# Discarded matmuls in TensorE's pauses, own PSUM banks for the transposed tokens, and the router inside the first expert

## The chip, the cores and the metric

One Trainium2 chip, all eight NeuronCores of it (two dies of four). Each core runs the same program on its own 4 of the 32 sequences, with the whole weights; no data goes between cores. The metric is the device time of the slowest core in microseconds.

## The reference

Two decoder layers with norms behind each sublayer. What matters here is the feed-forward part of layer 0, which holds an attention of its own and a mixture of eight experts.

```python
# x: (32, 64, 256); ctx: (32, 64, 64)
x = _layernorm(x + _L0_attn_ref(x, ...))          # elu(q)+1, elu(k)+1 linear attention, 16 heads
x = _layernorm(x + _L0_xattn_ref(x, ctx, ctx, ...))  # rms norms, rotation, causal softmax, 16 q heads on 4 kv
x = _layernorm(x + _L0_ffn_ref(x, ...))
x = _layernorm(x + _L1_attn_ref(x, ...))          # 32 heads in 8 groups, no mask
x = _layernorm(x + _L1_xattn_ref(x, ctx, ...))    # latent attention, weights folded ahead
x = _layernorm(x + _L1_ffn_ref(x, ...))           # ternary weights, 8-bit tokens

def _L0_ffn_ref(x, Wq, Wk, Wv, Wo, w_ln1, w_ln2, Wr, Wg, Wu, Wd):
    ...                                            # causal self-attention of rmsnorm(x) * w_ln1
    x = residual + h @ Wo.T
    xn = _rmsnorm(x, w_ln2)
    logits = xn @ Wr.T                             # 8 experts
    top_logits, top_idx = top_k(logits, 2); probs = softmax(top_logits)
    cw = zeros.at[token, top_idx].add(probs)
    y_e = (silu(xn @ Wg[e].T) * (xn @ Wu[e].T)) @ Wd[e].T      # all tokens, all 8 experts
    return x + sum_e cw[:, e] * y_e
```

## The kernel before

A core has 256 tokens: two **pairs** of sequences, 128 tokens each, which fill the partitions. The program is written out by hand, engine by engine, with semaphores between the engines: what stands first in an engine's list runs first. The sublayers follow each other:

1. `lin_*`: linear attention.
2. `soft_*(cross)`: causal attention on the context.
3. `soft_*(causal_self)` (kind "self0"): attention of the layer-0 feed-forward part, then the router.
4. `moe_*`: the eight experts.
5. `norm_*`: the norm behind them.
6. `soft_*(grouped)` (kind "self1"), with the folding of the latent weights between its steps.
7. `query_*` and `soft_*(latent)`: latent attention.
8. `ffn_*`: the ternary feed-forward part.

**The attentions.** `soft_pe`, `soft_act`, `soft_dve` and `soft_pool` each hand a list of stages with lags to `run`: in step t the stages run in list order, each on unit t minus its lag. A unit is a pair, and in "self1" half a pair (`upp` = 2, so a pair has two units, a = 0 and 1). TensorE's stages are `scores`, `project_values`, `turn` (transpose the exponentials), `values`, `turn_heads`, `project_out`, `turn_x` (transpose the normed tokens for the next projection, `pe_transpose_x`) and `project`. ScalarE takes the exponentials and copies (`act_copy_xt` L305), VectorE maximum (L1053), subtraction, head division, residual and norm, and GpSimd the inverse roots (L236, L271). PSUM has eight banks, `ps[:, 0..7]`.

**Fillers.** `keep_warm(bank, n)` issues n bf16 matmuls of 128x512 whose result nobody reads; the kernel has 64 of them in some of its pauses (L729). The causal mask is added by matmuls of the same form (L799).

**Exact products.** The experts' and the latent parts' matmuls take f32 operands in two parts, a rounded high part and the rest, and sum three products. A weight of 3072 columns is split in three pieces: ScalarE copies the high part (`split_high_act` L1472), VectorE or GpSimd subtracts for the low part (`split_low` L1477). `w_high`, `w_low` and `w_low_pool` count the pieces. Before, piece (expert 0, 0) and (0, 1) are split ahead, and (0, 2) and all of expert 1 during expert 0.

**The experts.** `moe_pe` runs gate_up of expert e (four quarters m of 12 matmuls, L1369), then down of expert e - 1 (24 matmuls, L1384), so the order is gate 0, gate 1, down 0, gate 2, down 1, and so on. For each quarter ScalarE takes Silu (L1416), VectorE the product (L1440), ScalarE its high part (L1421) and VectorE its low part (L1443). gate_up(e) waits for the splits of expert e. The next expert but one is loaded when both low-part counters say that the raw buffer is free.

**The router.** Before, each pair's transposes (L293) go to one PSUM bank, 5; ScalarE copies them to `xe`, TensorE multiplies with the router's weights (L920, 8 columns), ScalarE copies the logits (L1022), and only then may the next pair's transposes use the bank. GpSimd splits `xe` in two parts (L319, L321). VectorE then picks the two best experts and their shares (`route_dve`, L1316 to L1340) with ScalarE's exponential between (L1345), before its work on expert 0.

```python
                for kc in range(KC):
                    mm = pe.matmul(ps[:, 5, 0:E], xe[:, slot, kc], early.f_r[:, kc * E:(kc + 1) * E], start=kc == 0, stop=kc == 1)
                mm.then_inc(s.routed.sem, 1)
```

Other lines named below: L744 transposes the rotated queries of the cross attention, L755 projects queries and keys, L905 is an output projection, L1797 the absolute sum of a ternary weight, L983 an exponential, L1804 the sum over partitions of the ternary sums, L276 the scaling by the inverse root, L254 GpSimd's residual add, L1530 the transposes of the norm behind the experts, L1686 the query's first matmuls, L1739 their rotation on VectorE.

## Time and profile before

| | us |
|---|---|
| median of 3 runs | 308.93 (308.57 to 309.06) |
| the profiled execution's own time | 308.0 |
| its span, slowest core (core 0) | 306.2 |
| spans of the eight cores | 302.3 to 306.2 |
| busy: TensorE matmul, VectorE, ScalarE, GpSimd | 243.1, 195.4, 130.7, 104.1 |
| granted TensorE clock, mean of core 0 | 0.935 |

The page cuts the span into 40 slices of 7.7 us. A digit of the row PEclk is the granted clock of a slice in tenths, 9 standing for 90% or more. Full speed is 2.4 GHz; the other level seen is half of it. A row of the timeline gives the start, the duration of what it merges, the engine, line and shapes, and in brackets the idle time before it and what ended it. An f32 matmul has two records, one of the experts' rounded type has one.

### The profile page before, as it was taken

Reading aid. Unit: us, or ns where it says so; the run is one execution under the profiler, and the core shown is the slowest. Engines: PE = TensorE matmul, PEld = TensorE weight load, DVE = VectorE, ACT = ScalarE, POOL = GpSimd, SP = SyncE. Lnnn points to the kernel's source line nnn. Section 1 sums busy time; section 2 is a strip of 40 time slices with the busy share of each in tenths; the row PEclk is TensorE's granted clock in tenths of the full one; section 3 lists DMA queues with packets and bytes.
Section 4 is the critical chain, followed back from the end, with each engine's and each line's share of the span. In section 5 each row is a group of like instructions: output and inputs, shape, how many; then the busy total and the mean of one; then the engine's idle time right before and its main releaser. Section 6 shows DMA issues by size and latency. Waiting matters only on the chain.

```text
span 306.2 us, 4978 instructions; the slowest of 8 cores (302.3 to 306.2 us)
## 1 busy us (share of the span) xinstructions
PE 243.1 (79%) x1938; PEld 203.0 (66%) x1946; DVE 195.4 (64%) x383; ACT 130.7 (43%) x271; POOL 104.1 (34%) x96
## 2 busy tenths in 40 slices
PE   0476279499686999899999579899939999959883
PEld 0334127386486998889889467657829998837652
DVE  0077663767338697978887346787636888485753
ACT  0241153427245666567453154854624333234340
POOL 1071000210439783565443231200954766001100
PEclk9999789879859799999999889999978999999998
DMA  6999700000005235524992592000000000000001
GB/s 164 301 351 311 272 15 0 2 0 3 0 0 187 87 142 207 184 74 156 287 308 95 179 334 103 3 2 0 2 0 2 0 2 1 2 0 3 0 0 34
DMA packets 4007, 29.20 MB, mean 95 GB/s; under 512 B 656, under 2 KB 1424, under 8 KB 2192
## 3 DMA queue, kind: packets, MB, share of 16 engines
q1 hardware_dynamic: 3984, 28.89, 28.4%
q8 instruction: 15, 0.25, 0.3%
q14 instruction: 8, 0.07, 0.1%
HBM read 28.62 MB, written 0.26 MB: 94 GB/s over the span
## 4 chain that ended last, share of the span: by engine, by line
PE 42%; DVE 26%; ACT 9%; issue 8%; DMA 7%; SPq 6%; POOL 2%; POOLq 0%; DVEq 0%; ACTq 0%
PE ps L1369 9%; DMA big<-in_ffn 7%; DVE big_r L1443 5%; SPq L2013 4%; PE ps L905 4%; PE ps L755 3%; DVE work L1739 3%; PE ps L1384 3%; PE ps L866 2%; PE ps L1686 2%; PE ps L1579 2%; PE ps L1585 2%; DVE work L1440 2%; DVE mid_r L1477 2%; PE ps L729 2%
## 5 line engine op out<-in xcount | busy, mean ns | idle before, releaser
L1369 PE MATMUL ps<-big_r,mid_r 128*128 128x256 f32 x384 | 52.8, 300 | 7.2 <-DVE mid_r L1477 6.3
L1369 PEld LDWEIGHTS ps<-big_r,mid_r 128*128 128x128 f32 x384 | 50.7, 207 | 9.1 <-DVE mid_r L1477 7.5
L1477 POOL TENSOR_TENSOR mid_r<-big,mid_r 128x1024 fp32r<-128x1024 f32 x15 | 36.8, 2467 | 9.9 <-ACT mid_r L1472 9.9
L236 POOL TENSOR_TENSOR stat<-stat,tables 128x2 f32<-128x2 f32 (+1 forms) x10 | 6.7, 673 | 95.2 <-DVE stat L229 61.3
L1443 DVE TENSOR_TENSOR big_r<-work,big_r 128x256 fp32r<-128x256 f32 x32 | 38.0, 1191 | 0.9 <-ACT big_r L1421 0.2
L1472 ACT ACTIVATE mid_r<-big 128x1024 fp32r<-128x1024 f32 x24 | 25.2, 1051 | 0.3 <-DMA big<-in_experts 0.3
L1384 PE MATMUL ps<-mid_r,big_r 128*128 128x256 f32 x192 | 24.2, 283 | 0.0
L1384 PEld LDWEIGHTS ps<-mid_r,big_r 128*128 128x128 f32 x192 | 23.6, 192 | 0.0
L1755 POOL TENSOR_TENSOR work<-work 128x512 f32<-128x512 f32 x12 | 19.3, 1605 | 9.5 <-DVE work L1739 9.3
L1440 DVE TENSOR_TENSOR work<-work,ps 128x256 f32<-128x256 f32 x32 | 13.3, 417 | 14.1 <-ACT work L1416 10.7
L1421 ACT ACTIVATE big_r<-work 128x256 fp32r<-128x256 f32 x32 | 13.3, 414 | 19.1 <-DVE work L1440 18.9
L1739 DVE TENSOR_TENSOR work<-ps,tables 128x512 f32<-128x512 f32 x24 | 15.5, 686 | 6.8 <-PE ps L1686 6.0
L1686 PE MATMUL ps<-x_high,mid_r 128*128 128x256 f32 x96 | 16.9, 296 | 1.1 <-DVE XT_r L312 1.1
L1053 DVE TENSOR_REDUCE scores_max<-ps 128x16 f32<-128x1024 f32 x10 | 12.2, 1221 | 7.4 <-PE ps L810 3.9
L1416 ACT ACTIVATE work<-ps 128x256 f32<-128x256 f32 x32 | 12.1, 378 | 10.2 <-PE ps L1369 9.7
L1629 DVE TENSOR_TENSOR mid_r<-ps,mid_r 128x384 fp32r<-128x384 f32 x16 | 8.7, 555 | 12.0 <-ACT mid_r L1615 11.5
L729 PE MATMUL ps<-causal,ident_bf 128*128 128x512 bf16 x58 | 15.2, 380 | 0.5 <-issue 0.2
L1686 PEld LDWEIGHTS ps<-x_high,mid_r 128*128 128x128 f32 x96 | 14.3, 204 | 1.5 <-issue 1.5
L1579 PE MATMUL ps<-big 128*128 128x192 f32 x64 | 13.0, 348 | 2.7 <-DVE mid_r L1629 2.7
L983 ACT ACTIVATE work<-work 128x1024 f32<-128x1024 f32 x10 | 10.5, 1054 | 9.1 <-DVE work L1060 9.1
L827 PEld LDWEIGHTS ps<-tables,work 128*128 128x128 f32 x80 | 8.9, 141 | 7.8 <-ACT work L983 3.5
L827 PE MATMUL ps<-tables,work 128*128 128x128 f32 x80 | 10.7, 277 | 4.1 <-ACT work L983 2.2
(233 smaller groups left out, 480.0 us busy)
## 6 DMA issues: line engine op xcount, KB each, us to landing
big<-in_experts SPq DMA_DIRECT2D x8, 1536.0 KB, 7.9
big<-in_latent SPq DMA_DIRECT2D x2, 2048.0 KB, 15.8
big<-in_latent SPq DMA_DIRECT2D x1, 2560.0 KB, 11.0
big<-in_ffn SPq DMA_DIRECT2D x1, 2048.0 KB, 21.3
big<-in_early SPq DMA_DIRECT2D x1, 1544.0 KB, 16.6
big<-in_latent SPq DMA_DIRECT2D x1, 1536.0 KB, 9.8
small<-in_small SPq DMA_DIRECT2D x1, 964.5 KB, 11.9
big<-in_early SPq DMA_DIRECT2D x1, 768.0 KB, 6.8
```

Source lines behind the costliest of these rows:

```text
L729: nc.tensor.matmul(ps[:, bank, :], ident_bf[:, :], causal[:, :], start=True, stop=True)
L827: mm = pe.transpose(ps[:, 2 + half, n * P:(n + 1) * P], sd[:, us, (4 * half + n) * P:(4 * half + n + 1) * P], T.ident)
L1369: mm = pe.matmul(ps[:, 2 * n + m % 2, 0:GT], w[:, kc * I + m * P:kc * I + (m + 1) * P], x_parts[:, b, kc, c * GT:(c + 1) * GT], start=y + ...
L1384: mm = pe.matmul(ps[:, 4 + t, 0:D], hidden[:, us, a, m, t * P:(t + 1) * P], expert[slot][b].down[:, m * D:(m + 1) * D], start=m + y == 0, ...
L1440: dve.tensor_tensor(h_full[:, m % 2], silu[:, m % 2], ps[:, 2 + m % 2, 0:GT], ALU.mult).then_inc(moe.h.sem, 1)
L1443: dve.tensor_tensor(hidden[:, us, 1, m - 1], h_full[:, (m - 1) % 2], hidden[:, us, 0, m - 1].bitcast(F32), ALU.subtract).then_inc(moe.h_lo ...
L1472: nc.scalar.activation(piece_of(w_parts[e % 2][:, 0], n), piece_of(raw[e % 2], n), ACT.Copy).then_inc(moe.w_high.sem, 1)
L1477: eng.tensor_tensor(piece_of(w_parts[e % 2][:, 1], n), piece_of(raw[e % 2], n), piece_of(w_parts[e % 2][:, 0], n).bitcast(F32), ALU.subtra ...
L1579: mm = pe.matmul(bank[:, kc * QC:(kc + 1) * QC], lw.wq[:, at0 * D + kc * P:at0 * D + (kc + 1) * P], lw.wkcq[:, at0 * QC:(at0 + 1) * QC], s ...
L1686: mm = pe.matmul(ps[:, 2 * t + x, 0:GT], fold_q[:, a, kc, at0:at0 + P], (x_high, XT_r)[b][:, kc, bass.ds(i * GT, GT)], start=y + kc == 0, ...
L1739: ins = dve.tensor_tensor(turned[:, t, 2 * n:2 * n + 2].rearrange("p x (b s) -> p x b s", s=S), halves_in, table, ALU.mult)
L1755: pool.tensor_tensor(turned[:, b, 0::2], turned[:, b, 0::2], turned[:, b, 1::2], ALU.add).then_inc(qry.add.sem, 1)
```

## The change

- `keep_warm` in more places, 81 matmuls in all: 18 and 2 ahead of the two query transposes of "cross"; 3 ahead of its `turn_x` and 2 ahead of the transposes of its second pair; 3 ahead of each `turn_x` of "self0"; 4 ahead of the experts; 12 and 2 around the norm's transposes; 6, 22 and 4 from the last output projection of "self1" to the query.
- The transposes of the last pair of "cross" go behind the first pair's projection in "self0".
- The transposed tokens of "self0" get PSUM banks 4, 3 and 5 for themselves. ScalarE writes their high part straight from PSUM, VectorE the low part (`dve_store_low_xt`), and ScalarE's copies for the router come after that. In "self1" each pair has a bank, and pair 0's transposes come one step earlier.
- The router's matmuls of both pairs come behind the first quarter of expert 0, its steps on VectorE between that expert's quarters, and its exponential becomes a power on GpSimd.
- All of expert 1's pieces and (0, 2) are split in "self0": high parts on ScalarE, low parts on GpSimd, which also takes (0, 1) from VectorE. VectorE's rotation of the context and piece (0, 0) go between the two key spreads. GpSimd's residual adds go behind its inverse roots; the second absolute sum on ScalarE goes between the copies of the turned heads.

TensorE, end of the cross attention (`ps` is PSUM, `big` the weights, `XT` the transposed tokens, `causal` with `ident_bf` a filler or the mask). Before:

```order
L905 MATMUL ps<-big,work 128x256 x2
L293 MATMUL ps<-tables,work 128x128 x4
L755 MATMUL ps<-XT,big 128x128 x16
L799 MATMUL ps<-causal,ident_bf 128x512 x2
```

With the change:

```order
L921 MATMUL ps<-big,work 128x256 x2
L739 MATMUL ps<-causal,ident_bf 128x512 x3
L296 MATMUL ps<-tables,work 128x128 x2
L769 MATMUL ps<-XT,big 128x128 x8
L739 MATMUL ps<-causal,ident_bf 128x512 x2
L296 MATMUL ps<-tables,work 128x128 x2
L769 MATMUL ps<-XT,big 128x128 x8
L813 MATMUL ps<-causal,ident_bf 128x512 x2
```

The transposes of the second pair and three and two fillers stand between the halves of the projection, which was one block.

TensorE, end of the self-attention of layer 0 up to expert 1 (`tst` holds the ternary sums, `big_r` and `mid_r` tokens and expert weights). Before:

```order
L905 MATMUL ps<-big,work 128x256 x2
L293 MATMUL ps<-tables,work 128x128 x2
L920 MATMUL ps<-big,work 128x8 x2
L293 MATMUL ps<-tables,work 128x128 x2
L920 MATMUL ps<-big,work 128x8 x2
L1804 MATMUL ps<-tst,ones 128x2
L1369 MATMUL ps<-big_r,mid_r 128x256 x96
L1384 MATMUL ps<-mid_r,big_r 128x256 x24
```

With the change:

```order
L921 MATMUL ps<-big,work 128x256 x2
L739 MATMUL ps<-causal,ident_bf 128x512 x3
L296 MATMUL ps<-tables,work 128x128 x2
L739 MATMUL ps<-causal,ident_bf 128x512 x3
L296 MATMUL ps<-tables,work 128x128 x2
L1889 MATMUL ps<-tst,ones 128x2
L739 MATMUL ps<-causal,ident_bf 128x512 x4
L1438 MATMUL ps<-big_r,mid_r 128x256 x12
L1407 MATMUL ps<-big,work 128x8 x4
L1438 MATMUL ps<-big_r,mid_r 128x256 x84
L1455 MATMUL ps<-mid_r,big_r 128x256 x24
```

Both router blocks are gone from between the transposes; one of four matmuls stands behind the first quarter.

GpSimd, from the clearing of the value buffer to the experts (`stat` the inverse roots, `X` the tokens, `mid_r` the low parts of weights). Before:

```order
L254 TENSOR_TENSOR X<-X,work 128x256
L271 TENSOR_TENSOR stat<-stat,tables 128x1
L254 TENSOR_TENSOR X<-X,work 128x256
L271 TENSOR_TENSOR stat<-stat,tables 128x1
L319 CAST big_r<-work 128x2x128
L321 TENSOR_TENSOR big_r<-work,big_r 128x2x128
L319 CAST big_r<-work 128x2x128
L321 TENSOR_TENSOR big_r<-work,big_r 128x2x128
L699 COPY work<-ctx_tok 128x128 x2
L1487 COPY cwe<-cw 128x2
L1477 TENSOR_TENSOR mid_r<-big,mid_r 128x1024 x2
```

With the change:

```order
L1558 TENSOR_TENSOR mid_r<-big,mid_r 128x1024 x5
L273 TENSOR_TENSOR stat<-stat,tables 128x1 x2
L256 TENSOR_TENSOR X<-X,work 128x256 x2
L709 COPY work<-ctx_tok 128x128 x2
L1565 TENSOR_TENSOR share<-tst,share 128x2
L1570 COPY cwe<-cw 128x2
L1904 TENSOR_SCALAR big<-big,tst 128x2048
L1570 COPY cwe<-cw 128x2
L1558 TENSOR_TENSOR mid_r<-big,mid_r 128x1024
```

Five splits stand ahead of the inverse roots, the token splits are gone, and the roots come ahead of the adds.

The diff, its core:

```diff
-        XT_BANK = {"cross": 2, "self1": 6}
+        def xt_bank(L, p, kc):
+            return (4, (3, 5)[kc])[p] if L.kind == "self0" else 2 if L.kind == "cross" else p
...
 pe_transpose_x:
-            wait_freed(nc.tensor, L.s.xe, unit, 1)
+            if not L.router:
+                wait_freed(nc.tensor, L.s.xe, unit, 1)
-            if L.router:
-                wait_freed(nc.tensor, L.s.lg, unit, 1)
             if L.kind == "self1":
-                wait_freed(nc.tensor, fold.x_low, unit, 1)
+                wait_done(nc.tensor, L.s.subbed, 2 * PAIRS - 1)
...
+        def act_copy_router_xt(L, unit):
+            wait_done(nc.scalar, L.s.xt_stored, unit)
+            for kc in range(KC):
+                a = nc.scalar.activation(xe[:, unit, kc, :], ps[:, xt_bank(L, unit, kc), kc * P:(kc + 1) * P], ACT.Copy,
+                                         scale=L.xt_scale[:, kc:kc + 1])
+            a.then_inc(L.s.xe.sem, 1)
...
-        def pool_store_xt(L, unit, slot, pair):
+        def dve_store_low_xt(L, unit):
+            for kc in range(KC):
+                nc.vector.wait_ge(L.s.x_high.sem, L.s.x_high.base + (KC + kc + 1 if unit else KC))
+                own = slice(unit * P, (unit + 1) * P)
+                ins = nc.vector.scalar_tensor_tensor(out=x_parts[:, 1, kc, own], in0=ps[...], scalar=L.xt_scale[:, kc:kc + 1],
+                                                     in1=x_parts[:, 0, kc, own].bitcast(F32), op0=ALU.mult, op1=ALU.subtract)
+            ins.then_inc(L.s.xt_stored.sem, 1)
...
-            turn_x = turn + 3
+            turn_x = turn + (2 if kind == "self1" else 3)
...
 soft_pe, project:
                 if L.kind == "cross":
+                    keep_warm(5, 2 if p else 18)
                     wait_done(pe, s.xq, p)
...
                 if L.kind == "self0":
+                    if p == PAIRS - 1:
+                        keep_warm(2, 2)
+                        pe_transpose_x(cross, p, slot)
                     wait_done(pe, cross.s.xe, p)
...
 soft_pe, project_out:
+                    if L.kind == "self1" and p == PAIRS - 1:
+                        keep_warm(3, 6)
                     wait_done(pe, s.avT, u)
...
 soft_pe, turn_x:
+                if L.kind == "cross":
+                    if p == PAIRS - 1:
+                        return
+                    keep_warm(3, 3)
+                if L.kind == "self0":
+                    keep_warm(2, 3)
+                if L.kind == "self1" and p == PAIRS - 1:
+                    keep_warm(3, 11)
                 if a == L.upp - 1:
                     pe_transpose_x(L, p, slot)
-            def route(i, k):
...
 soft_act:
+            def split_ahead(i, k):
+                if k == 0:
+                    split_high_act(0, 2)
+                    split_high_act(1, 0)
+                else:
+                    act.wait_ge(fold.kv.sem, 4)
+                    split_high_act(1, 1)
+                    split_high_act(1, 2)
...
             if L.kind == "self0":
-                stages += [(lambda i, k: k or ternary_sum_act(1), g.project)]
+                stages += [(lambda i, k: k or ternary_sum_act(1), g.out)]
+                stages += [(copy_last_xt, g.project)]
+                stages += [(split_ahead, g.project)]
...
 soft_dve, spread_k:
+                if p == 0:
+                    dve.wait_ge(cross.s.vbd.sem, PAIRS)
+                    rotate_kv_dve()
+                    split_low(dve, moe.w_low, 0, 0)
...
 soft_pool:
+            if L.kind == "self0":
+                pool.wait_ge(fold.kv.sem, 4)
+                pool.wait_ge(moe.w_low.sem, 1)
+                split_low(pool, moe.w_low, 0, 1)
+                split_low(pool, moe.w_low_pool, 0, 2)
+                split_low(pool, moe.w_low_pool, 1, 0)
+                split_low(pool, moe.w_low, 1, 1)
+                split_low(pool, moe.w_low_pool, 1, 2)
...
-                stages += [(post(lambda p, slot: pool_store_x(L, p, slot, p)), g.out)]
+                stages += [(post(lambda p, slot: pool_store_x(L, p, slot, p)), g.out + 2)]
...
+        def route_pe():
+            for p in range(PAIRS):
+                wait_done(pe, s.xe, p)
+                for kc in range(KC):
+                    mm = pe.matmul(ps[:, 6, p * E:(p + 1) * E], xe[:, p, kc], early.f_r[:, kc * E:(kc + 1) * E], ...)
+            mm.then_inc(s.routed.sem, 1)
...
 moe_pe, gate_up:
+                    if u + m == 0:
+                        route_pe()
...
 split_piece:
-            elif m < PIECES and e + 1 < E:
+            elif 0 < m < PIECES and 1 <= e < E - 1:
...
 moe_dve, gated:
+                    if u == 0:
+                        if m == 1:
+                            route_top_dve(0)
+                            route_top_dve(1)
+                            route_gap_dve()
+                        if m == 2:
+                            route_shares_dve()
+                        if m == 3:
+                            route_weights_dve()
-                    if m == 2 and e + 1 < E:
+                    if m == 2 and 1 <= e < E - 1:
...
 moe_pool:
+            pool.wait_ge(moe.gap.sem, 1)
+            pool.tensor_tensor(share[:, 0], tst[:, 9:10].broadcast_to([P, PAIRS]), share[:, 0], ALU.pow).then_inc(moe.ex.sem, 1)
...
 norm_pe:
+            keep_warm(1, 12)
...
 query_pe, make:
                 if k == 0:
+                    keep_warm(5, 4)
...
 block.tensor:
             ternary_total_pe()
-            wait_sublayer(pe, causal_self)
+            keep_warm(1, 4)
+            wait_done(pe, causal_self.s.xt_stored, PAIRS - 1)
             moe_pe()
...
             latent_keys_pe()
+            keep_warm(1, 2)
...
 block.vector:
-            dve.wait_ge(cross.s.vbd.sem, PAIRS)
-            rotate_kv_dve()
-            for n in range(2):
-                split_low(dve, moe.w_low, 0, n)
```

## Rows read from the trace of the kernel before

**Rows 1.** the page's clock row, the list of cores, and two stretches.
```profile
PEclk9999789879859799999999889999978999999998
...
core 0: 306.2 us, clock 0.935
...
core 0: us, PE busy (x) PEld busy (x) DVE busy (x) ACT busy (x) POOL busy (x), PEclk, DMA share, GB/s
82.00:92.40 10.40, 8.88 (x39) 8.36 (x40) 3.19 (x21) 4.34 (x11) 4.72 (x9) 0.51 0.00 0
103.00:174.00 71.00, 62.73 (x505) 60.64 (x504) 56.85 (x83) 39.16 (x75) 34.96 (x21) 1.00 0.52 177
```

**Rows 2.** chain of waits to 46 us (start us, us, what).
```profile
20.51 21.29 DMA big<-in_ffn
41.82 2.00 ACT up_q L1797 x2
...
44.77 0.96 ACT work L983
```

**Rows 3.** timeline, TensorE (start us, us, engine, what, [idle before it <- releaser]).
```profile
35.34 0.66 PE L744 MATMUL ps<-tables,work 128*128 128x128 f32 x2 [4.67 <-DVE work L1106]
```

**Rows 4.** timeline, from the first L0 attention into the second.
```profile
56.67 0.63 ACT L305 ACTIVATE XT<-ps,small 128x128 f32<-128x128 f32 x2 [1.65 <-PE ps L293]
...
59.55 6.38 PE L755 MATMUL ps<-XT,big 128*128 128x128 f32 x32
...
60.05 2.35 DVE L1477 TENSOR_TENSOR mid_r<-big,mid_r 128x1024 fp32r<-128x1024 f32 x2
...
67.50 1.23 DVE L1053 TENSOR_REDUCE scores_max<-ps 128x16 f32<-128x1024 f32 x1 [0.25 <-PE ps L810]
```

**Rows 5.** timeline, projection records; chain of waits, eight fillers; both at full clock.
```profile
19.16 1.06 PE L382 MATMUL ps<-XT,big 128*128 128x128 f32 x8
...
288.45 1.73 PE ps L729 x8
```

**Rows 6.** timeline, end of the second attention; and L276 over the span (min/median/max ns).
```profile
82.27 0.35 DVE L276 TENSOR_SCALAR work<-work,stat 128x256 f32<-128x256 f32 x1 [0.67 <-POOL stat L271]
...
83.72 0.66 PE L293 MATMUL ps<-tables,work 128*128 128x128 f32 x2 [0.36 <-ACT logits L1022]
...
86.65 8.52 PE L1369 MATMUL ps<-big_r,mid_r 128*128 128x256 f32 x48
...
L276 DVE TENSOR_SCALAR work<-work,stat x2: 344/348/353, 80.8 to 82.3; 128x256 f32<-128x256 f32 x2
```

**Rows 7.** GpSimd's weight splits and VectorE's L1443 over the span (min/median/max ns).
```profile
L1477 POOL TENSOR_TENSOR mid_r<-big,mid_r x15: 2381/2414/2605, 91.0 to 160.8; 128x1024 fp32r<-128x1024 f32 x15
...
L1443 DVE TENSOR_TENSOR big_r<-work,big_r x32: 408/766/2192, 92.9 to 165.4; 128x256 fp32r<-128x256 f32 x32
```

**Rows 8.** timeline of TensorE, experts 1 and 3, on core 0 and then on core 3.
```profile
97.72 7.50 PE L1369 MATMUL ps<-big_r,mid_r 128*128 128x256 f32 x48 [2.54 <-DVE mid_r L1477]
...
117.49 1.22 PE L1369 MATMUL ps<-big_r,mid_r 128*128 128x256 f32 x8 [0.33 <-DVE mid_r L1477]
...
96.04 6.01 PE L1369 MATMUL ps<-big_r,mid_r 128*128 128x256 f32 x48 [2.48 <-DVE mid_r L1477]
...
115.38 3.14 PE L1369 MATMUL ps<-big_r,mid_r 128*128 128x256 f32 x24 [0.25 <-DVE mid_r L1477]
```

**Rows 9.** timeline of TensorE, norm behind the experts.
```profile
172.59 0.67 PE L1530 MATMUL ps<-tables,X 128*128 128x128 f32 x4 [3.17 <-DVE X L1515]
...
174.00 2.67 PE L755 MATMUL ps<-XT,l1a_w 128*128 128x128 f32 x12 [0.53 <-ACT XT L1537]
```

**Rows 10.** timeline, last output projection; chain of waits, query (start us, us, what).
```profile
223.22 1.13 PE L905 MATMUL ps<-l1a_w,work 128*128 128x256 f32 x4 [1.35 <-ACT work L1016]
...
227.31 0.66 PE L293 MATMUL ps<-tables,X 128*128 128x128 f32 x2 [2.73 <-DVE XT_r L312]
...
229.05 5.98 PE ps L1686 x36
```

97 lines of the change are left out of this document (50 added, 47 removed).

## The prediction, made before the changed kernel ran

> **What bounds the kernel now.** I read the page's clock row and the list of cores first. TensorE is granted less than full speed in several slices [rows 1]; its mean is 0.935 over 306.2 us; taken as a mix of full and half speed, that is 2 x 0.065 x 306.2 = 40 us at 1.2 GHz. In the experts, from 103 to 174 us, the clock is 1.00, TensorE is busy 62.7 of 71 us and VectorE 56.9 [rows 1]: both are near their limit there. Then the chain of waits: up to 44.8 us it goes through the last load, the 2.0 us sum that ScalarE makes of it, one weight split and the first exponential [rows 2]. After that no DMA is on the chain until the end; it alternates between TensorE and the engine that empties PSUM, so a pause is worth what follows it. I went through the pauses in the timeline, and took the experts' starts on two cores with different clocks.
>
> **Part 1, the start: 0.** The 18 + 2 fillers (discarded matmuls) come while TensorE waits 4.67 us for the rotated queries [rows 3]. A filler is 1.73/8 = 0.216 us at full clock [rows 5], so 18 take 3.9 us and fit. The scores may be done 1.5 us sooner, but ScalarE cannot start the exponential before its queue is through the sum and the split, 44.77 us [rows 2], and neither moves. If the load landed early, up to 1 us could be gained here; nothing on this core.
>
> **Part 2, into the second attention: -2.9.** Before, both pairs' transposes stand ahead of both projections, which take 6.38 us for 32 records at the half clock [rows 4]. Now pair 0 is projected when its copy ends, 56.67 + 0.63 = 57.3. At full clock a record is 1.06/8 = 0.13 [rows 5], 16 take 2.1: 59.4. Two fillers 0.4, the transposes of pair 1 0.4, the copy 0.6, 16 records 2.1: 63.1. Two causal matmuls and the scores of pair 0 add some 1.5: 64.6, where the first maximum started at 67.50 [rows 4]. ScalarE has two splits of 1.0 between the copies, over at 63.0, in time for the queries of pair 1. VectorE spreads the keys of pair 0 (1.3), rotates (0.9), splits one piece (1.2, half of 2.35 [rows 4]) and spreads pair 1's by 64.4: no later than the scores. So 2.9 us, and the stage behind keeps its pace: four steps of 1.23 on VectorE. GpSimd's five pieces are 5 x 2.41 = 12.1 us [rows 7], from 63 to 75; the squares of this attention come at 76 (79 less 2.9). VectorE reads PSUM in that stretch, so I cost the shared work at nothing. The second absolute sum, 2.1 us on ScalarE, goes between the two copies of turned heads, where ScalarE is idle 2.4: nothing.
>
> **Part 3, the end of that attention to the first expert: -2.4.** The second scaling ended at 82.27 + 0.35 [rows 6], and the second transposes waited for the router's copy until 83.72. They now follow the scaling: 82.65, +0.44 = 83.1; two copies 0.63: 83.7; the low part of the last half on VectorE, at most 0.4: 84.1. The total and four fillers end at 84.25 too. The experts began at 86.65 [rows 6]. One unknown: GpSimd's residual add now stands right behind the root that frees the scaling. VectorE's instructions with two SBUF inputs take 408 ns alone and up to 2192 beside GpSimd's 2.41 us [rows 7], so a 256-wide add (a quarter of that, 0.6) may hold the scaling up by 0 to 0.6. The scaling reads a single SBUF tensor and took 344 to 353 ns both times, with GpSimd at work beside the second [rows 6], so I take 0.
>
> **Part 4, expert 0: -3.75, and the next two: -0.3.** From the first expert's start to the second's is 97.72 - 86.65 = 11.07 us, in which 48 matmuls ran at half clock for the first six and then waited 2.5 for VectorE's split L1477 [rows 6, 8]. At full clock 24 take 3.14 [rows 8], so 48 take 6.3; the router's eight records of 128-wide weights add 1.06 [rows 5]; no split is left to wait for: 7.3. For the router ScalarE makes its four copies by 85.0, before TensorE asks at 85.8. VectorE's 17 small steps (some 2.2 us) spread over three quarters of 1.57: they fit, but leave it behind. That is why I do not book the whole second expert: with the full clock throughout it, core 3 took 19.34 us from expert 1 to expert 3 where core 0, 3.4 us of it at half clock, took 19.77 [rows 8]. So VectorE's chain sets this pace, and the gain is 0.3 to 0.4.
>
> A rule of the skill is weighed here. Rows first: half clock from 82 to 92.4 us, 0.51 in that stretch [rows 1], costs expert 0 alone its two quarters at 2.9 instead of 1.57, 2.7 us. By the Trainium skill, TensorE: Matmul & The Clock Gate, Part 1, the ramp penalty is under 1% of a typical kernel's span; by that all clock terms together would be below 3.1 us (an estimate from the page) and the time about 303. The trace disagrees: some 40 us of it are at half clock [rows 1].
>
> **Part 5, the norm behind the experts: -1.25.** The twelve fillers take 2.6 us and the pause is 3.17 less the wait for the last sum, so they end as the transposes are released, 172.6 [rows 9]. The projection then runs at full clock: 12 records in 1.6 instead of 2.67, and the first fold's too.
>
> **Part 6, before the query: +0.5.** After the last output projection at 223.22 come 22 fillers, not 11 (both of its units call them): 1.0 + 4.75 puts the transposes at 229.0, where VectorE released them at 227.3 [rows 10], 1.7 late. Transposes are 0.2 shorter, and the first 36 matmuls of the query take 4.7 instead of 5.98 [rows 10], 1.3 less; pair 0's transposes and copies moved into the folds cost about 0.35 more, less what they leave. I add 0.5, between -0.3 (the pause covers them) and +1.9 (nothing given back).
>
> **Sum.** -2.9 - 2.4 - 3.75 - 0.3 - 1.25 + 0.5 = -10.1 us. The profiled execution took 308.0, 0.9 below the median 308.93; against the median 298.8. A measurement of this kernel can tell about 0.2%, 0.6 us, from no change.
>
> **Rivals.**
> - *The clock falls once more* (chance 0.16). Around 54 to 58 us TensorE still works only 1.1 + 0.65 + 0.4 us before pair 0's projection. If one passage goes to half clock on the slowest core, part 2 gives nothing, or part 3 and 4 lose their clock share: 2.9 to 4. Near 302. For it: the two slices from 54 to 69 us show 8 and 7 [rows 1] behind just such a stretch, and what stands in it now is still mostly pauses; against: three fillers and the projection itself now come sooner behind one another.
> - *The experts run at TensorE's pace* (0.08). GpSimd has one split less to do, so VectorE is held up less: another 1 to 2 us off, 297.3.
> - *ScalarE or GpSimd ahead of time is late* (0.08). ScalarE's pieces between the query copies, or the add beside the scaling, take 0.6 to 2 us back: 300.3.
> - *Slower: fillers at half clock* (0.03). If fillers do not hold the clock, each costs 0.43 and stands in front of awaited work: 28 around the last projection take 12 instead of 6 (+6 on part 6), 12 at the norm +2.6, seven before the experts +1.5, and parts 2, 3 and 5 are gone, part 4 down to about -1. 308.9 + 9 = 318. It decides once a pause starts at half clock: from then on its fillers take twice the pause that they were counted for, and with the other parts gone 1 us of lateness is enough to end behind the kernel before.
> - *The dense stretch itself slows* (0.01). More discarded work on eight cores could lower the level in the experts. Of those 71 us 62.7 are matmuls [rows 1]; the gain of 10.1 is gone when the level is 62.7/72.8 = 0.86. Against: 1.00 over 71 us with all cores at it [rows 1]. The Trainium skill, TensorE: Matmul & The Clock Gate, Part 1, has a third level, 13/16, once three cores of a die run dense matmuls; by that level they would take 62.7 x 3/13 = 14.5 us more (an estimate from the page), 313. No row here shows it.
> - *No effect to measure* (0.02): gains eaten by a combination of these.
>
> **How the numbers follow.** The forecast has 0.62, so 298.8. Its own unknowns are -1.3 (parts 4, 6) to +1.5 (parts 3, 6). The range takes in the falling clock and the faster experts: 296.2 to 302.6. Faster 0.94, within 0.2% 0.02, slower 0.04.
>
> **What would show it.** Right: full clock from 41 us to the end; first exponential at 44 to 45; first maximum of the second attention near 64.6; experts at 81.3 and expert 1 at 88.6 with no wait for L1477's successor; expert 3 at 108; the projection after the norm in 1.6; the query some 7.2 us behind the last output projection. Wrong: half clock at 55 to 63 or 79 to 85, a maximum after 66.5, fillers of 0.43, or a second expert that starts less than 8 us ahead of before.

## The result and the profile after

The changed kernel takes 299.43 us, median of 5 runs, against 308.93: a ratio of 0.970 (95% interval 0.967 to 0.973), 3% faster. The forecast was 298.8 with a range of 296.2 to 302.6. Some timed executions of nearly every kernel here, the one before too, were slower, with a lower granted clock on some of a die's cores; the ratios leave them out, so where a median seems too high for its ratio, the ratio counts, and e7 below has none.

The page of the profile after has this clock row (of core 4, the slowest):

```profile
PEclk9979997999999999999999999999999999999999
```

and the list of cores has:

```profile
core 0: 296.1 us, clock 0.988
...
core 4: 296.7 us, clock 0.987
```

Where the page of before shows twelve slices of 8 or less in that row [rows 1], two are left. Windows of core 0, the core of the rows before (busy time of each engine, clock, DMA share, GB/s):

```profile
core 0: us, PE busy (x) PEld busy (x) DVE busy (x) ACT busy (x) POOL busy (x), PEclk, DMA share, GB/s
34.00:42.00 8.00, 6.90 (x55) 2.97 (x52) 4.94 (x17) 0.77 (x2) 0.69 (x1) 1.00 0.36 130
46.50:49.90 3.40, 3.40 (x24) 1.95 (x22) 0.69 (x1) 1.54 (x2) 0.00 (x0) 0.50 0.00 0
50.00:294.00 244.00, 219.95 (x1859) 184.38 (x1866) 169.47 (x324) 118.26 (x246) 96.56 (x74) 1.00 0.21 75
```

The half clock of 34 to 41 us is gone, but a new one stands at 46.5 us; from 50 to 294 us the clock is full (it is half again in the last microseconds, as before). The mean is 0.988 instead of 0.935 [rows 1].

The timeline of core 0 from the first exponential into the second attention, which answers to [rows 2, 4]:

```profile
44.93 1.04 ACT L1015 ACTIVATE work<-work 128x1024 f32<-128x1024 f32 x1
...
46.02 1.56 PE L841 MATMUL ps<-tables,work 128*128 128x128 f32 x8 [2.52 <-ACT work L1015]
...
47.38 1.91 PE L739 MATMUL ps<-causal,ident_bf 128*128 128x512 bf16 x4
...
58.53 0.63 ACT L305 ACTIVATE XT<-ps,small 128x128 f32<-128x128 f32 x2 [1.65 <-PE ps L296]
...
59.21 2.05 PE L769 MATMUL ps<-XT,big 128*128 128x128 f32 x16 [0.71 <-ACT XT L305]
...
66.25 1.23 DVE L1088 TENSOR_REDUCE scores_max<-ps 128x16 f32<-128x1024 f32 x1 [0.25 <-PE ps L824]
```

The first two TensorE rows show the new half clock: eight transposes in 1.56 us (1.04 at full clock), and four fillers in 1.91 (0.81 for three at full clock). Then pair 0's copy at 58.53, its 16 projection records in 2.05, and the first maximum at 66.25, where it was 67.50 before.

The timeline around the first experts, which answers to [rows 6, 8]:

```profile
80.96 1.46 POOL L256 TENSOR_TENSOR X<-X,work 128x256 f32<-128x256 f32 x2
81.03 0.80 DVE L278 TENSOR_SCALAR work<-work,stat 128x256 f32<-128x256 f32 x1 [0.67 <-POOL stat L273]
...
81.88 0.44 PE L296 MATMUL ps<-tables,work 128*128 128x128 f32 x2 [0.86 <-DVE work L278]
...
83.42 1.69 PE L1438 MATMUL ps<-big_r,mid_r 128*128 128x256 f32 x12
...
84.95 0.96 PE L1407 MATMUL ps<-big,work 128*128 128x8 f32 x8
...
85.76 10.32 PE L1438 MATMUL ps<-big_r,mid_r 128*128 128x256 f32 x84
...
98.84 3.13 PE L1438 MATMUL ps<-big_r,mid_r 128*128 128x256 f32 x24
...
108.60 3.13 PE L1438 MATMUL ps<-big_r,mid_r 128*128 128x256 f32 x24 [0.25 <-DVE mid_r L1558]
```

No router block stands between the transposes, the router's eight records take 0.96 behind the first quarter, and the 84 records behind it run without a pause through expert 1. Expert 0 starts at 83.42 (86.65 before), expert 1 6.73 us later (11.07 before), expert 3 at 108.60 (117.49).

The norm behind the experts, answering to [rows 9]:

```profile
161.35 2.54 PE L739 MATMUL ps<-causal,ident_bf 128*128 128x512 bf16 x11 [0.81 <-DVE X L1541]
...
163.72 0.66 PE L1614 MATMUL ps<-tables,X 128*128 128x128 f32 x4
...
165.13 1.61 PE L769 MATMUL ps<-XT,l1a_w 128*128 128x128 f32 x12
```

Twelve records of the projection in 1.61 instead of 2.67. The last output projection and the query, answering to [rows 10]:

```profile
213.21 1.13 PE L921 MATMUL ps<-l1a_w,work 128*128 128x256 f32 x4
...
214.18 4.91 PE L739 MATMUL ps<-causal,ident_bf 128*128 128x512 bf16 x22
...
216.41 0.41 DVE L244 TENSOR_SCALAR X<-work,stat 128x256 f32<-128x256 f32 x1 [0.68 <-POOL stat L238]
...
218.93 0.38 PE L296 MATMUL ps<-tables,X 128*128 128x128 f32 x2
...
220.39 0.48 PE L1771 MATMUL ps<-x_high,mid_r 128*128 128x256 f32 x2 [0.22 <-DVE XT_r L323]
```

The scaled norm is there at 216.8 us, the transposes start at 218.93: TensorE is still in its fillers.

Durations between marks that every kernel has, on core 0, in us. "Max" is the first maximum of the second attention, "last product" VectorE's last addition of the experts, "fold" ScalarE's first copy of the folding, "rotation" the sixth rotation on VectorE. All come from the starts of these instructions in the traces. The first exponential started at 44.68 us before and at 44.93 after.

| from, to | before | after | moves alone (e1) | fillers alone (e2) |
|---|---|---|---|---|
| first exponential, max | 22.82 | 21.32 | 20.90 | 22.41 |
| max, output projection | 9.84 | 9.84 | 9.85 | 9.84 |
| to expert 0 | 9.31 | 7.33 | 7.33 | 9.81 |
| expert 0 to expert 1 | 11.07 | 6.73 | 10.86 | 10.94 |
| expert 1 to expert 3 | 19.78 | 18.45 | 18.45 | 20.57 |
| expert 3 to last product | 51.97 | 51.98 | 51.96 | 51.92 |
| last product to fold | 8.48 | 6.96 | 9.21 | 6.95 |
| fold to last output projection | 45.28 | 45.67 | 46.02 | 45.28 |
| to rotation | 12.44 | 12.32 | 12.30 | 12.56 |
| to the end | 70.55 | 70.54 | 70.55 | 70.53 |

The sum after is 0.25 (a later load) - 1.50 - 1.98 - 4.34 - 1.33 + 0.01 - 1.52 + 0.39 - 0.12 - 0.01 = -10.15 us, which is the difference of the two spans on core 0, 306.2 and 296.1. The slowest core after is another one, 296.7, so the metric gained 9.5.

### The profile page after: what moved, and what is told of

The parts are those of the page before. It is cut to its first block, busy times and chain, and to the rows that moved or that the text cites. A ratio compares the mean times of both kernels' runs of the same rounds, so it can differ in the third digit from the quotient of the medians.

```text
span 296.7 us, 5144 instructions; the slowest of 8 cores (293.0 to 296.7 us)
## 1 busy us (share of the span) xinstructions
PE 250.3 (84%) x2027; PEld 200.7 (68%) x2027; DVE 191.8 (65%) x385; ACT 131.3 (44%) x273; POOL 105.5 (36%) x96
## 4 chain that ended last, share of the span: by engine, by line
PE 34%; DVE 23%; issue 8%; ACT 6%; POOL 1%; POOLq 0%; DVEq 0%; ACTq 0%
PE ps L1438 9%; DVE big_r L1515 4%; DVE work L1824 3%; PE ps L739 3%; PE ps L1455 3%; PE ps L921 3%; PE ps L1669 2%; PE ps L1771 2%; PE ps L1663 2%; PE ps L1792 2%; DVE work L1512 2%; PE ps L1675 1%; DVE mid_r L1558 1%; DVE mid_r L1713 1%; DVE work L1095 1%
## 5 line engine op out<-in xcount | busy, mean ns | idle before, releaser
L1438 PE MATMUL ps<-big_r,mid_r 128*128 128x256 f32 x384 | 48.9, 286 | 4.7 <-DVE mid_r L1558 3.6
L1438 PEld LDWEIGHTS ps<-big_r,mid_r 128*128 128x128 f32 x384 | 46.6, 192 | 6.9 <-DVE mid_r L1558 4.6
L1558 POOL TENSOR_TENSOR mid_r<-big,mid_r 128x1024 fp32r<-128x1024 f32 x17 | 41.3, 2450 | 6.7 <-ACT mid_r L1553 6.7
L739 PE MATMUL ps<-causal,ident_bf 128*128 128x512 bf16 x145 | 36.7, 387 | 0.7 <-DVE X L1541 0.6
L1515 DVE TENSOR_TENSOR big_r<-work,big_r 128x256 fp32r<-128x256 f32 x32 | 35.1, 1099 | 0.9
L739 PEld LDWEIGHTS ps<-causal,ident_bf 128*128 128x128 bf16 x145 | 14.0, 100 | 14.0 <-issue 0.9
L1771 PE MATMUL ps<-x_high,mid_r 128*128 128x256 f32 x96 | 15.8, 282 | 0.2 <-DVE XT_r L323 0.2
L841 PE MATMUL ps<-tables,work 128*128 128x128 f32 x80 | 11.5, 290 | 5.1 <-ACT work L1015 3.3
L841 PEld LDWEIGHTS ps<-tables,work 128*128 128x128 f32 x80 | 9.5, 148 | 8.8 <-ACT work L1015 4.6
L1713 DVE TENSOR_TENSOR mid_r<-ps,mid_r 128x384 fp32r<-128x384 f32 x16 | 8.6, 555 | 10.6 <-ACT mid_r L1699 10.1
L1663 PE MATMUL ps<-big 128*128 128x192 f32 x64 | 12.3, 336 | 2.8 <-DVE mid_r L1713 2.8
L1015 ACT ACTIVATE work<-work 128x1024 f32<-128x1024 f32 x10 | 10.5, 1054 | 9.1 <-DVE work L1095 9.1
## 6 DMA issues: line engine op xcount, KB each, us to landing
big<-in_latent SPq DMA_DIRECT2D x1, 2560.0 KB, 10.8
```

Source lines behind the costliest of these rows:

```text
L739: nc.tensor.matmul(ps[:, bank, :], ident_bf[:, :], causal[:, :], start=True, stop=True)
L841: mm = pe.transpose(ps[:, 2 + half, n * P:(n + 1) * P], sd[:, us, (4 * half + n) * P:(4 * half + n + 1) * P], T.ident)
L1438: mm = pe.matmul(ps[:, 2 * n + m % 2, 0:GT], w[:, kc * I + m * P:kc * I + (m + 1) * P], x_parts[:, b, kc, c * GT:(c + 1) * GT], start=y + ...
L1515: dve.tensor_tensor(hidden[:, us, 1, m - 1], h_full[:, (m - 1) % 2], hidden[:, us, 0, m - 1].bitcast(F32), ALU.subtract).then_inc(moe.h_lo ...
L1558: eng.tensor_tensor(piece_of(w_parts[e % 2][:, 1], n), piece_of(raw[e % 2], n), piece_of(w_parts[e % 2][:, 0], n).bitcast(F32), ALU.subtra ...
L1663: mm = pe.matmul(bank[:, kc * QC:(kc + 1) * QC], lw.wq[:, at0 * D + kc * P:at0 * D + (kc + 1) * P], lw.wkcq[:, at0 * QC:(at0 + 1) * QC], s ...
```

## Experiments

Ratios are to the kernel before on the same chip, with 95% intervals; the changed kernel's is 0.970 (0.967 to 0.973).

**Moves without fillers, and fillers without moves.** e1 takes all 81 new fillers out:

```diff
-                    keep_warm(5, 2 if p else 18)
...
-                        keep_warm(2, 2)
                         pe_transpose_x(cross, p, slot)
...
-                    keep_warm(3, 3)
...
-            keep_warm(1, 12)
```

> All 81 added fillers are taken out of the changed kernel, everything else stays. Theory A (moves and fillers each carry about half of the gain of 9.5): the moves keep the earlier projection of pair 0, the transposes without the router's copy and the second expert without its 2.5 us wait, some 4 to 5 us; the half clock comes back at 55 to 60, 82 and 174 us. 303.5 to 305. Rival B (the clock was the whole gain, the moves only make room): 307.5 to 309. Rival C (the fillers are ornament): 299 to 300.5.

Measured: 0.986 (0.981 to 0.990), 304.2 us. Theory A holds, 4.4 us of gain. But the place is not the one that I had in mind. Core 0 around expert 0, TensorE:

```profile
82.23 2.93 PE L1429 MATMUL ps<-big_r,mid_r 128*128 128x256 f32 x12 [0.98 <-DVE big_r L331]
...
84.96 1.71 PE L1398 MATMUL ps<-big,work 128*128 128x8 f32 x8
...
86.52 12.50 PE L1429 MATMUL ps<-big_r,mid_r 128*128 128x256 f32 x84
```

The wait of 2.5 us for the split [rows 8] is gone, and nothing comes of it: 10.86 us from expert 0 to expert 1. At half clock for its first 9 us, TensorE itself is the limit; the columns of e1 show that the moves gain ahead of expert 0 and behind expert 1. From the last product to the fold core 0 loses 0.7, but over the cores it is 8.1 to 9.2 us in e1 and 8.3 to 9.2 before.

e2 is the kernel before with fillers at the same places:

```diff
                 if L.kind == "cross":
+                    keep_warm(5, 2 if p else 18)
                     wait_done(pe, s.xq, p)
...
+            keep_warm(1, 12)
...
+            keep_warm(1, 4)
             wait_sublayer(pe, causal_self)
```

> The kernel before with 82 fillers at the same places (those between the halves of the projection left out, since it has no halves). Theory A: the projection after the cross attention gains 2, the first expert 1.3 at most because the wait for VectorE's split stays, the norm 1.3, the query costs 0.3: 304 to 305.5. Rival B: 299.5 to 301. Rival C: 308 to 309. If A is additive, the gains of this kernel and of e1 add up to 9.5.

Measured: 0.998 (0.994 to 1.003). My theory A missed here: fillers alone gain nothing that can be told, and the two gains don't add up to 9.5. The list of cores and the experts of core 1, where the clock was full from 22 to 93 us:

```profile
core 0: 305.8 us, clock 0.972
core 1: 299.5 us, clock 0.986
```

```profile
82.19 6.29 PE L1378 MATMUL ps<-big_r,mid_r 128*128 128x256 f32 x48
...
92.17 7.50 PE L1378 MATMUL ps<-big_r,mid_r 128*128 128x256 f32 x48 [3.69 <-DVE mid_r L1486]
```

48 records in 6.29 us, and then 3.69 us of waiting for VectorE's split, before 2.54 [rows 8]. Expert 1 comes 9.98 us behind expert 0 instead of 11.06 on this core, and in the longer pause the clock falls, so that the next two experts take 20.03 instead of 19.89. Cores on which it fell once more ahead of that, as core 0 with 20.57, are 3 to 6 us longer (0.8 to 2.2 of that is a later first exponential), and the slowest counts. So from expert 0 to expert 1 the clock alone gives 0.1 to 1.1 us, the moves alone 0.0 to 0.7 (10.37 to 11.04 over the cores), and both 4.3: TensorE at half clock and VectorE's split are two limits beside each other, and the change lifts both. (The first exponential to max is the other place: with the clock full there, cores 1, 3, 5 and 7 of e2 take 20.8 us, and 22.3 to 22.6 before.)

**Which fillers.** e12 takes out only the ten ahead of the experts:

```diff
-                if L.kind == "self0":
-                    keep_warm(2, 3)
...
-            keep_warm(1, 4)
             wait_done(pe, causal_self.s.xt_stored, PAIRS - 1)
```

> The changed kernel without the ten fillers ahead of the experts (3, 3 and 4), all else kept, the early split too. Theory Q (in the first expert the clock counts only where nothing else waits): half clock from 80 to 90 us, TensorE works through expert 0 without a pause at half speed, the second expert starts 10.8 us behind the first instead of 6.73: 303 to 303.8. Rival R (the early split alone is worth the 2.5 us of the wait that is gone): 300.5 to 301.5.

Measured: 0.974 (0.968 to 0.980), 301.7 us, between the two forecasts and nearer to R's. Half clock came back on all eight cores, at 79 to 85 us, but for 3.4 us on four, 6.8 on two and 10.2 on two, and expert 1 started 8.1 to 10.5 us behind expert 0. The half clock of Q is there, but its 10.8 us was too much: I had taken the longest stretch for every core.

**The new half clock at 46 us.** e3 and e4:

```diff
-                    keep_warm(5, 2 if p else 18)
+                    keep_warm(5, 2 if p else 0)
```

> The changed kernel without the 18 fillers ahead of the first query transposes. In its trace the half clock of 34 to 41 us is gone, but one of 3.4 us now stands behind the pause ahead of the exponentials' transposes (46.0 us on core 0), where eight transposes took 1.56 instead of 1.09 and four fillers 1.91 instead of 0.81. Theory D (the 18 move the half clock from where work is hidden to where it is not): it goes back to 34 us, and the time falls by 1.5 to 2 us, to 297.4 to 298. Rival E (it is there with or without the 18, or TensorE's scores come too late without them): 299.4 or up to 301.

```diff
-                    keep_warm(2, {"cross": (6, 2), "self0": (2, 2), "latent": (8, 0)}[L.kind][u])
+                    keep_warm(2, {"cross": (16, 2), "self0": (2, 2), "latent": (8, 0)}[L.kind][u])
```

> The changed kernel with 16 fillers instead of 6 in the pause ahead of the first exponentials' transposes of the cross attention. Ten more take 2.2 us of a pause of 2.5 us on core 0, 3.3 on core 4. Theory D: no half clock at 46 us, and 1.5 to 1.9 us less from there on: 297.5 to 298. Rival E (the half clock moves on to the next pause at 57 us, or the fillers end late where the load is early): 299 to 300.

Measured: e3 0.965 (0.962 to 0.968), 297.7 us; e4 0.963 (0.958 to 0.969), 296.7 us. Theory D holds in e3 on all eight cores, in e4 on six. In e3, core 0:

```profile
43.97 1.47 PE L739 MATMUL ps<-causal,ident_bf 128*128 128x512 bf16 x6
...
45.69 1.09 PE L841 MATMUL ps<-tables,work 128*128 128x128 f32 x8 [0.26 <-ACT work L1015]
...
46.84 0.81 PE L739 MATMUL ps<-causal,ident_bf 128*128 128x512 bf16 x3
```

Without the 18 the scores run at half clock and end 1.5 and 1.9 us later (41.97 and 44.03 us instead of 40.52 and 42.10), and there is next to no pause left in front of the transposes (0.26 us), so the clock stays full there. First exponential to max is 19.7 us on all eight cores, 21.3 on seven of eight in the changed kernel. In e4, core 0, where the load had come early:

```profile
42.90 3.40 PE L739 MATMUL ps<-causal,ident_bf 128*128 128x512 bf16 x15 [0.16 <-issue]
...
43.78 1.06 ACT L1015 ACTIVATE work<-work 128x1024 f32<-128x1024 f32 x1 [0.84 <-DVE work L1095]
...
46.14 1.04 PE L841 MATMUL ps<-tables,work 128*128 128x128 f32 x8
```

The exponential ended at 44.84, the transposes follow the last filler at 46.14 with no pause: sixteen are too many here, 1.2 us late. On two other cores of e4, the slowest one among them, the clock fell all the same, at 47 us.

The fall at 46 us is a draw, and the changed kernel's profile is an unlucky one. The changed kernel, e5, e6, e7 and e12 have the same program up to there, and in their profiles it fell on 7, 6, 6, 3 and 2 cores, 24 of 38 (cores 4 and 5 of e5 are left out, see below). Without the 18 fillers (e3, e10, e11) it fell on 3 of 24, with the 18 and 11 or 16 behind them (e4, e8, e9) on 2 of 24. So both edits make it rare, and neither rules it out.

**The fillers before the query.** e5 issues 11 instead of 22:

```diff
-                if L.kind == "self1" and p == PAIRS - 1:
+                if L.kind == "self1" and p == PAIRS - 1 and a:
                     keep_warm(3, 11)
```

> The changed kernel with 11 instead of 22 fillers behind the last output projection of the grouped attention (only the last of the two units issues them). In its trace the norm is ready at 216.8 us and the transposes start at 218.93. Theory G (the second eleven are 2.1 us of pure lateness): transposes right behind the scaling, full clock kept, 2.0 us less: 297.3 to 297.7. Rival H (without them the clock falls before the query, whose first products then run at half clock as before): 299 to 300.

Measured: 0.961 (0.951 to 0.970), an interval that reaches the changed kernel's, so here the stages decide. From the last output projection to the rotation it is 10.3 instead of 12.3 us on all eight cores, with the clock full, here and in e8 to e11, which have the same edit: theory G, 2.0 us.

**Undoing one move.** e6 splits expert 1 during expert 0 again (its high parts on ScalarE, its low parts on VectorE and GpSimd):

```diff
-                    split_high_act(1, 0)
-                else:
-                    act.wait_ge(fold.kv.sem, 4)
-                    split_high_act(1, 1)
-                    split_high_act(1, 2)
...
-            elif 0 < m < PIECES and 1 <= e < E - 1:
+            elif 0 < m < PIECES and e < E - 1:
```

> The changed kernel with the three pieces of expert 1 split during expert 0, as before, all else kept. In the kernel before, the last of these splits on VectorE ended 8.0 us after the first Silu of expert 0. Theory I (the clock and the early split are both needed, each alone moves nothing because the other still sets the start of expert 1): expert 1 starts 8.0 us behind the first Silu of 85.3 us, at 93.4 instead of 90.15, and about 1 us more is lost up to expert 3: 303.3 to 304.3. Rival J (the clock alone carries it and the split follows faster at full clock): 299.4 to 301.

Measured: 0.997 (0.993 to 1.000): all of the gain is gone, twice what theory I said. Core 0:

```profile
83.11 4.55 PE L1430 MATMUL ps<-big_r,mid_r 128*128 128x256 f32 x36
...
90.35 0.18 DVE L1391 TENSOR_TENSOR cw<-hot 128x16 f32<-128x16 f32 x1
...
90.87 2.33 POOL L1551 TENSOR_TENSOR mid_r<-big,mid_r 128x1024 fp32r<-128x1024 f32 x1
...
93.30 6.98 PE L1430 MATMUL ps<-big_r,mid_r 128*128 128x256 f32 x34 [5.64 <-issue]
```

Expert 1 waits 5.6 us, and not for VectorE's piece, which is done at 89.3. With the router inside expert 0, the shares `cw` are ready at 90.5 only, and GpSimd's split stands behind them in its list; it ends at 93.2. In that pause the clock falls to half, and expert 1's 48 records take 8.65 us. 12.5 us to expert 1 and 20.5 to 20.9 to expert 3, on every core. So the early split is not one gain among several: with GpSimd's list in this order, it is what the router's place needs.

e7 puts the router's matmuls ahead of the first quarter:

```diff
-                    if u + m == 0:
-                        route_pe()
...
+            route_pe()
             moe_pe()
```

> The changed kernel with the router's matmuls ahead of the first quarter of expert 0 instead of behind it. They can start when the router's copies end at 84.05 us and take 0.96, so the quarter starts at 85.0 instead of 83.42. Theory K (TensorE sets the start of expert 1): 1.6 later at the start, less the 0.96 that is no longer inside, 0.6 us more: 299.8 to 300.3. Rival L (VectorE's chain, which the first Silu starts, sets the pace): 1.5 us more, 300.7 to 301.2.

Measured: 301.8 us for the profiled execution, more than both theories said, and no ratio. The stages tell. Where the clock stayed full (cores 0, 1, 5, 6 and 7), output projection to expert 0 is 8.45 instead of 7.33 us, expert 0 to 1 5.83 instead of 6.73, up to expert 3 18.43 instead of 18.45: 0.2 us more, less than both theories said for it: expert 0 comes 1.12 us later and not 1.6, since pair 0's products start (80.55 us on core 0) while pair 1's copies still run (to 80.93). On cores 2, 3 and 4 the clock fell at 83 to 85 us, and the same stretch is 1.5 to 3.0 us longer. In the changed kernel no core shows such a fall. (Of the time of core 2, the slowest, 2.1 us more are the fall at 46 us, ahead of this edit.) So the router's place gives little by itself; with its eight short matmuls ahead of the first quarter the clock fell there on three of eight cores, with them behind it on none of 24 (the changed kernel, e3, e4). That it hangs on these matmuls is not shown by another run.

**Versions that beat both.** All four have the edit of e5. e8 has that of e4 with it, e9 the same with 11 for 16, e10 that of e3, and e11 is e10 with one wait more:

```diff
-                    keep_warm(2, {"cross": (6, 2), "self0": (2, 2), "latent": (8, 0)}[L.kind][u])
+                    keep_warm(2, {"cross": (11, 2), "self0": (2, 2), "latent": (8, 0)}[L.kind][u])
```

```diff
         def pool_store_x(L, unit, slot, pair):
             wait_done(nc.gpsimd, L.s.y, unit)
+            if L.kind == "self0":
+                wait_done(nc.gpsimd, L.s.xo, PAIRS - 1)
```

> Both cheaper places together: 16 fillers ahead of the first exponentials' transposes and 11 behind the last output projection. If the two savings add up (2.8 us of the earlier run, 2.0 by theory G): 294.4 to 295.2. If rival H holds: 296.5 to 297.5.

> The 18 kept, 11 fillers ahead of the first exponentials' transposes, 11 behind the last output projection. In the run with 16, on the core whose load had come early (sum of ScalarE at 40.0 us), the exponential ended at 44.84 and the transposes followed the last filler without a pause at 46.14: 1.2 us late. Theory M (16 are too many where the load is early): the transposes come right behind the exponential on every core, 0.5 to 1 us less than with 16 where that counts, 294.0 to 295.0. Rival N (11 leave a pause of 1.5 us on cores with a late load, in which the clock falls again): 296.5 to 297.5.

> None of the 18, 6 fillers ahead of the transposes as in the changed kernel, 11 behind the last output projection. The half clock lies at 36 us, under the wait for the load, and the query comes 2.0 earlier (the run without the 18 took 297.66): theory D with G gives 295.4 to 296.0. If either saving was luck of one run: 297 or more.

> The kernel of the run e10, and GpSimd's two residual adds of the layer-0 self-attention wait until VectorE has scaled both pairs. In the changed kernel the second scaling took 0.80 instead of 0.35 us beside these adds. Theory O (shared access holds it up): from the last output projection but one to expert 0 it is 0.45 us less, 295.0 to 295.5 in all. Rival P (the adds now hold up the low parts of the tokens, which read one SBUF operand too): 0, or up to 0.5 slower.

Measured: e8 0.955 (0.947 to 0.964), 295.4 us; e9 0.955 (0.949 to 0.961), 295.2 us; e10 0.957 (0.951 to 0.963), 297.2 us; e11 0.963 (0.957 to 0.969), 298.7 us; the kernel before took 310.2 us beside e9 to e12. e8 to e10 can't be told apart by their time. None came as low as its forecast. e10's time is in the range that its expectation gave to a saving that was luck: two of its cores had the fall at 47 us again. In the stages e9 does what M says: first exponential to projection 12.67 to 12.81 us on all cores, against 12.66 to 13.88 with 16. In e11 the scaling is short again:

```profile
78.09 0.35 DVE L280 TENSOR_SCALAR work<-work,stat 128x256 f32<-128x256 f32 x1 [0.67 <-POOL stat L275]
78.36 0.60 DVE L333 SCALAR_TENSOR_TENSOR big_r<-ps,small,big_r 128x128 fp32r<-128x128 f32 x2
...
78.59 1.42 POOL L258 TENSOR_TENSOR X<-X,work 128x256 f32<-128x256 f32 x2 [0.53 <-DVE work L280]
```

0.35 instead of 0.80 us, and output projection to expert 0 takes 6.88 instead of 7.33 on every core: theory O, to the hundredth. But the kernel is not faster, and two things stand against the gain. The first is on every core. In expert 3 of e10 (core 3) and of e11 (core 0):

```profile
110.36 4.96 POOL L1558 TENSOR_TENSOR mid_r<-big,mid_r 128x1024 fp32r<-128x1024 f32 x2 [1.76 <-ACT mid_r L1553]
...
110.86 2.19 DVE L1515 TENSOR_TENSOR big_r<-work,big_r 128x256 fp32r<-128x256 f32 x1
```

```profile
109.55 4.96 POOL L1560 TENSOR_TENSOR mid_r<-big,mid_r 128x1024 fp32r<-128x1024 f32 x2 [2.09 <-ACT mid_r L1555]
...
109.71 2.54 DVE L1517 TENSOR_TENSOR big_r<-work,big_r 128x256 fp32r<-128x256 f32 x1
```

GpSimd's split starts 29.50 us behind expert 0 in e11 and 29.16 in e10, VectorE's low part stands beside it and takes 2.54 instead of 2.19 us, and the stretch from expert 3 to the last product is 52.3 us where no load is late, instead of 51.95: 0.34 of the 0.45 us go back. Why GpSimd starts later stays open. The second is the load of the last expert's weights. Core 1 of e11:

```profile
142.95 1.06 ACT L1555 ACTIVATE mid_r<-big 128x1024 fp32r<-128x1024 f32 x1 [1.38 <-DMA big<-in_experts]
...
147.97 2.30 PE L1440 MATMUL ps<-big_r,mid_r 128*128 128x256 f32 x17 [1.37 <-DVE mid_r L1560]
```

ScalarE waits for the weights, and TensorE behind it: 52.9 us there, and 52.9 and 53.4 on two more cores. This is not e11's own, nor does it come with an early expert 0. From issue to landing that load takes 6.1 to 9.7 us; on each of the eleven cores where it took 9.0 or more (three of e3, one of e9, four of e10, three of e11) ScalarE waited 1.2 to 1.9 us and the stretch was 52.4 us or longer, one of them with expert 0 as late as 84.9 us. In the profiles of the changed kernel and the one before it took 8.5 at most and cost nothing. The overlapping intervals don't tell e11 from e10.

## Why the forecast held, and which of its steps did not

The sum was -10.1 on core 0, and -10.15 came out. That it fits so well is luck: part 2 gave 1.65 us less than its term and part 3 0.4 less, parts 4 to 6 gave 2.1 more. Of the signs that were to show it right, the full clock from 41 us, the first maximum near 64.6 us (66.25) and the experts at 81.3 (83.42) did not come.

- **Part 1, start.** The exponential did not move (+0.25, a later load), as said. The step that the 18 fillers fit into the wait and cost nothing failed: e3 is 1.7 us faster without them (0.965 against 0.970; the intervals touch, but the stage is 1.6 us shorter on seven cores). They end the scores up to 2 us sooner, and the pause that opens behind them brings the half clock at 46 us. I had asked whether the fillers fit in front of the awaited work, not what pause they make behind it.
- **Part 2, -2.9.** -1.25 with the start. Without the new half clock it is 22.82 - 19.71 = 3.1 (e3, e9), so the size of the moves and the full clock together was right (2.9), and the rival of a clock that falls once more came true on seven of eight cores, 8 to 12 us ahead of the place that I named, and at 1.6 instead of 2.9 us. Most of this part are the moves: e1, without any new filler, takes 20.90 us, less than the changed kernel.
- **Part 3, -2.4.** -1.98. The unknown that I took as 0 was 0.45: the scaling took 0.80 us beside GpSimd's adds, and 0.35 when e11 took these away. That it reads a single SBUF tensor was no protection, and its 0.35 us in the rows before, which I had relied on, came of the order. GpSimd's cast stood beside the second scaling there, and once alone:

```profile
82.35 0.53 POOL L319 CAST big_r<-work 128x256 fp32r<-128x256 f32 x1
...
85.11 0.40 POOL L319 CAST big_r<-work 128x256 fp32r<-128x256 f32 x1 [1.43 <-ACT work L305]
```

The scaling started at 82.27 us [rows 6], 0.08 ahead of the cast, and it was the cast that took longer. In the changed kernel the add starts 0.07 us ahead of the scaling, and the scaling takes longer. The Trainium skill, SBUF — State Buffer, Who interferes with whom, says that tensor_scalar in a 2-port mode takes the port pair that VectorE shares with GpSimd, and that an instruction with one SBUF input outside these modes does not. The first agrees with 0.80 against 0.35; and the product of a PSUM and an SBUF operand, 0.60 for two in e11 right beside the same adds and 0.59 in the changed kernel, agrees with the second. By this rule a hold-up could have been booked.
- **Part 4, -3.75 and -0.3.** -4.34 and -1.33. This term missed by as much as part 2's, the other way: I had held that VectorE's chain sets the pace of expert 1 whatever is split ahead. 18.45 us in every kernel with the early split, at either clock ahead of it (e1, e12), says otherwise: before, GpSimd had the last piece of expert 1 to split inside expert 1 too, 2.41 us more in which VectorE's instructions of 0.4 us are held up [rows 7]. e6 agrees, with 20.5 to 20.9 us when that split is back, but has a stretch of half clock in it; no run moved this piece alone. The rival that VectorE is held up less, 1 to 2 us, came true in this term.
- **Part 5, -1.25.** -1.52 with the fold's first matmuls; e2 shows the same 6.95 us without any move, on all eight cores, and e1 8.1 to 9.2 without the fillers, as before. This is the one place where fillers alone pay on every core.
- **Part 6, +0.5.** +0.27. The transposes came 5.72 us behind the output projection, as 1.0 + 4.75 had it, and the query 7.18; the folds took 0.39 more. That 11 of the 22 are pure lateness is e5's 2.0 us.
- **The slower rivals.** In this profile, between 30 and 290 us, no new filler of core 0 ran at half clock; the four of 1.91 us are the kernel's old ones. The mean clock of 1.00 over 244 us, with TensorE busy 220 of them and all eight cores in the same work, shows no slower level in the dense stretch of this profile. But that level exists. The clock row of e5's page (core 5):

```profile
PEclk9998888888888888888888889999999999999999
```

On its cores 4 and 5 the granted clock is 0.81 from 24 to 182 us, and from expert 3 to the last product they take 53.5 us instead of 51.96; the other six cores are at full clock in the same stretch. The kernel before has cores with a mean of 0.84 too, in one of its timed executions, so nothing ties this level to the new fillers. The Trainium skill, TensorE: Matmul & The Clock Gate, Part 1, has such a level at 13/16 for a whole die, once three of its cores run dense matmuls. The 0.81 agrees with the level; the eight cores at 1.00 in the changed kernel, and the two at 1.00 on the same die in e5, do not agree with the condition.

What stays open: why on some cores the half clock lasts 3.4 us and on others up to three times that after the same pause, as in e12. No run here varied only that.

## What to carry to other kernels

A matmul that fills a pause is worth what stands directly behind that pause on the chain; count it so that it ends with the wait, look at which pause it opens further on, and look at all cores, since the slowest counts. Before moving work out of one limit (a half clock, a split), ask what the second limit at the same place is: from expert 0 to expert 1 either edit alone gave 0 to 1.1 us and both gave 4.3. And when work moves to a later place, follow every queue in which something stands behind its result, as GpSimd's splits behind the router's shares.

## What the runs showed of the hardware

- Small differences between cores decide: with a pause of 2.52 us ahead of the transposes the clock fell on core 0, with one of 2.24 us in the same place it stayed full on core 2 of the same execution, whose stretch to the max took 19.71 instead of 21.32 us. In five profiles of the same program up to there the clock fell on 24 of 38 cores. Since every core has such a draw, the slowest of eight mostly has a fall in it.
- A tensor_scalar from SBUF to SBUF, 128x256 in f32, took 0.35 us alone and 0.80 where a GpSimd addition had started 0.07 us ahead of it, on all cores. Where it started 0.08 us ahead of a GpSimd cast, it kept its 0.35, and the cast took 0.53 instead of 0.40.
- The load of the last expert's weights, 1536 KB, took 6.1 to 9.7 us from issue to landing on the cores of these profiles. At 9.0 and more it became a wait of 1.2 to 1.9 us on ScalarE, and mostly 0.4 to 1.2 us more from expert 3 to the last product (2.5 on core 7 of e3, where the clock fell behind the wait).
- The granted clock has a level between half and full: 0.81 for 159 us on cores 4 and 5 of e5, with TensorE busy 69.9 of the 71 us from 103 to 174, while cores 6 and 7 of the same die stood at 1.00.
